# Stacking keys and queries of eight heads first, and turning the other eight heads' keys by DMA inside the attention body

### What is the reference?

```python
x = x + attn_a(layernorm(x))      # the change is in here
x = x + ffn(layernorm(x))
x = x + attn_b(layernorm(x))      # linear attention
x = x + ffn(layernorm(x))

def attn_a(x):                    # H, D = 16, 8
    q, k, v = split(x @ qkv_w.T + qkv_b)      # (H, N, D) each
    q, k = rope(q), rope(k)
    a = softmax(q @ k.T * D ** -0.5)
    return (a @ v) @ proj_w.T + proj_b
```

### Which lines change?

The keys and queries of chunk 0 are stacked for heads 0 to 7 only before the maxima begin: VectorE does the keys and the queries of chunk 0, GpSimd the keys of chunks 1 to 3. The keys of heads 8 to 15 are stacked by GpSimd in the body, all their repeats included, and turned by 32 DMA transposes; the maxima of units 4 and 5 wait for them chunk by chunk. GpSimd also stacks the remaining heads of the first queries, and the queries of chunks 1 to 3, later than before. TensorE makes the key products of all chunks ahead of most query and value products. The exponentials have a buffer of their own instead of the memory of the stacked keys. The diff is cut to its core.

```diff
-POOL_K = 2
-DVE_K = CHUNKS - POOL_K
+EARLY_HEADS = H // 2
...
+        probs = sb("probs", [P, PROBS, 512], F32)
         first_raw = sb("first_raw", [P, 3104 + 4 * 512], F32)
-        first = first_raw[:, 0:(4 + CHUNKS + POOL_K) * 512].rearrange("p (a t c) -> p a t c", t=TPC, c=C)
+        first = first_raw[:, 0:(2 + 2 * CHUNKS) * 512].rearrange("p (a t c) -> p a t c", t=TPC, c=C)
         qn = qn_raw[:, :].bitcast(BF16).rearrange("p (t h s) -> p t h s", t=NT, h=H)
         kn = kn_raw[:, :].bitcast(BF16).rearrange("p (t h s) -> p t h s", t=NT, h=H)
         kn_rows = kn_raw[:, :].bitcast(BF16).rearrange("p (t s) -> p t s", t=NT)
         qn_rows = qn_raw[:, :].bitcast(BF16).rearrange("p (t s) -> p t s", t=NT)
-        kraw, krot, ktmp, qtmp = (first[:, m] for m in range(4))
-        qraw, kraw_pool = first[:, 4:4 + CHUNKS], first[:, 4 + CHUNKS:]
-        probs = kn_raw[:, 0:PROBS * 512].rearrange("p (b n) -> p b n", b=PROBS)
+        qtmp, qraw = first[:, 0], first[:, 1:1 + CHUNKS]
+        half = EARLY_HEADS * D
+        krot, ktmp = first[:, 1 + CHUNKS, :, 0:half], first[:, 1 + CHUNKS, :, half:2 * half]
+        kraw = first[:, 2 + CHUNKS:]
...
-        start_keys = [("keys", 1, i) for i in range(CHUNKS - 1)]
-        EARLY = len(start_keys)
-        start_keys += [("keys", 1, CHUNKS - 1)] + [("keys", g, i) for g in range(2, QUADS) for i in range(CHUNKS)]
+        start_keys = [("keys", 1, i) for i in range(CHUNKS)]
...
+            def turn_other_keys(i):
+                sp.wait_ge(late_split, i + 1)
+                for g in range(QUADS // 2, QUADS):
+                    for t in range(i * TPC, (i + 1) * TPC):
+                        rows = kn_rows[:, t, SL * HQ * g:SL * HQ * (g + 1)]
+                        sp.dma_start_transpose(kb[:, 2 * g:2 * g + 2, t * P:(t + 1) * P], rows).then_inc(kdma_s[i], 16)
+            def queries_split(n):
+                return chunk_of(n) + 2 if n >= QUADS else 1
...
-                    sp.wait_ge(q_split, chunk_of(n + 2) + 1)
+                    sp.wait_ge(q_split, queries_split(n + 2))
                     turn_queries(qa, queries_s, n + 2)
+                if n < CHUNKS:
+                    turn_other_keys(n)
...
+            def rotate(z, i, m, heads, add_bias=True):
+                cols = slice(heads[0] * D, heads[1] * D)
+                nh = heads[1] - heads[0]
+                z = z[:, :, cols]
+                if add_bias:
...
+            def stack_q(i, heads=(0, H)):
+                pool.wait_ge(q_taken, i + 1)
+                rotate(qraw[:, i], i, 0, heads)
+                split(qraw[:, i], qn[:, i * TPC:(i + 1) * TPC], heads, (0, 8, S_C), (16, 24),
+                      S_C + 8).then_inc(q_split, 1)
+            def stack_early_k(i):
                 pool.wait_ge(k_taken, i + 1)
-                if i > DVE_K:
-                    pool.wait_ge(split_s, i)
-                z = kraw_pool[:, i - DVE_K]
-                link(rotate(z, i, 1))
+                rotate(kraw[:, i], i, 1, (0, EARLY_HEADS))
                 pool.wait_ge(split_s, i)
-                split(z, kn[:, i * TPC:(i + 1) * TPC], (0,), (8,), S_C).then_inc(split_s, 1)
+                split(kraw[:, i], kn[:, i * TPC:(i + 1) * TPC], (0, EARLY_HEADS), (0,), (8,), S_C).then_inc(split_s, 1)
+            def stack_other_k(i):
+                heads = (EARLY_HEADS, H)
+                rotate(kraw[:, i], i, 1, heads, add_bias=i > 0)
+                k = kn[:, i * TPC:(i + 1) * TPC]
+                link(split(kraw[:, i], k, heads, (0, 16), (8, 24), S_C))
+                pool.tensor_copy(k[:, :, EARLY_HEADS:, S_C + 8:S_C + 8 + D],
+                                 k[:, :, EARLY_HEADS:, 0:D]).then_inc(late_split, 1)
...
-            for i in range(DVE_K, CHUNKS):
-                stack_k(i)
-            for i in range(CHUNKS):
-                pool.wait_ge(qv_taken, 2 * i + 2)
+            for i in range(1, CHUNKS):
+                stack_early_k(i)
+            def add_value_bias(i):
+                pool.wait_ge(v_taken, i + 1)
...
+            add_value_bias(0)
+            add_value_bias(1)
+            pool.wait_ge(q_split, 1)
+            put_max(0)
+            add_value_bias(2)
+            add_value_bias(3)
+            pool.wait_ge(split_s, CHUNKS)
+            stack_other_k(0)
+            stack_other_k(1)
+            put_max(1)
+            stack_other_k(2)
+            stack_other_k(3)
+            put_max(2)
+            stack_q(0, (EARLY_HEADS, H))
             for i in range(1, CHUNKS):
-                pool.wait_ge(q_split, i)
-                if i == 1:
-                    pool.wait_ge(split_s, CHUNKS)
-                put_max(i - 1)
+                put_max(i + 2)
                 stack_q(i)
+            put_max(CHUNKS + 2)
...
-                k = kn[:, t, :, :]
+                k = kn[:, t, 0:EARLY_HEADS, :]
...
             apply_norm(0)
+            first_ht(0)
             apply_norm(1)
-            first_ht(0)
+            first_ht(1)
             apply_norm(2)
-            store_qv(0)
-            first_ht(1)
+            store_q(0)
+            first_ht(2)
+            store_k(1)
+            repeats(0)
             apply_norm(3)
-            store_qv(1)
-            first_ht(2)
+            first_keys(0)
+            store_k(2)
             first_ht(3)
-            repeats(0)
-            first_keys(0)
+            store_k(3)
             first_queries()
-            act.wait_ge(k_taken, DVE_K)
-            store_k(2)
-            store_qv(2)
-            repeats(1)
-            first_keys(1)
-            store_k(3)
-            store_qv(3)
-            repeats(2)
-            first_keys(2)
+            store_v(0)
+            for i in range(1, CHUNKS):
+                repeats(i)
+                first_keys(i)
+                store_q(i)
+                store_v(i)
...
+                if m == 0:
+                    for i in range(CHUNKS):
+                        act.wait_ge(kdma_s[i], 16 * TPC * QUADS // 2)
...
-            for i in range(2):
-                first_turn(i)
-                for part in range(3):
-                    qkv(i, part)
+            first_turn(0)
+            qkv(0, 0)
+            first_turn(1)
+            qkv(0, 1)
+            qkv(1, 0)
+            qkv(0, 2)
             first_turn(2)
+            qkv(2, 0)
             first_turn(3)
             first_keys(0)
+            qkv(3, 0)
             first_queries()
-            for part in range(3):
-                qkv(2, part)
...
+                if n in (QUADS, QUADS + 1) and t == 0 and pr == 0:
+                    pe.wait_ge(kdma_s[j], 16 * TPC * QUADS // 2)
...
-                if s == 0:
-                    first_keys(1)
-                    qkv(3, 0)
-                elif s == 1:
-                    qkv(3, 1)
-                    qkv(3, 2)
-                elif s == 2:
-                    first_keys(2)
-                elif s == 3:
+                if s < STEPS - 2:
+                    if s % UT == 0:
+                        qkv(s // UT + 1, 1)
+                        qkv(s // UT + 1, 2)
+                    else:
+                        first_keys(s // UT + 1)
+                elif s == STEPS - 2:
                     pe.wait_ge(k_taken, CHUNKS)
-                    pe.wait_ge(qv_taken, 2 * CHUNKS)
+                    pe.wait_ge(q_taken, CHUNKS)
+                    pe.wait_ge(v_taken, CHUNKS)
                     turn_next()
-                elif s <= 5:
                     turn_next()
-                    if s == 5:
-                        first_keys(3)
-                else:
+                elif s <= STEPS:
                     turn_next()
-                    if s >= 7:
-                        turn_next()
...
+            def stack_first_k():
+                dve.wait_ge(k_mm, 1)
                 dve.wait_ge(w1_s, 16)
-                if i >= 1:
-                    dve.wait_ge(q_split, 1)
                 bias = wcol("qkv_b", C, 2 * C).unsqueeze(1).broadcast_to([P, TPC, C])
-                dve.tensor_tensor(kraw, ps[:, B_K, :].rearrange("p (t c) -> p t c", t=TPC), bias,
+                dve.tensor_tensor(kraw[:, 0], ps[:, B_K, :].rearrange("p (t c) -> p t c", t=TPC), bias,
                                   ALU.add).then_inc(k_taken, 1)
-                dve.wait_ge(k_taken, i + 1)
-                rotate(kraw, i)
-                split(kn[:, i * TPC:(i + 1) * TPC], (0,), (8,), S_C).then_inc(split_s, 1)
+                dve.wait_ge(k_taken, 1)
+                rotate(kraw[:, 0, :, 0:EARLY_HEADS * D])
+                split(kn[:, 0:TPC], (0,), (8,), S_C).then_inc(split_s, 1)
...
-            stack_k(0)
+            stack_first_k()
             stack_first_q()
-            for i in range(1, DVE_K):
-                stack_k(i)
```

More of the change, by code:

```diff
@@ L234, in build @@
         k_mm = sem("k_products_ready")
-        qv_mm = sem("qv_products_ready")
+        q_mm, v_mm = sem("q_products_ready"), sem("v_products_ready")
         k_taken = sem("k_taken")
-        qv_taken = sem("qv_taken")
```

(96 more changed lines are left out.)

### What does the profiler show before the change?

How to read it: one execution, slowest core, us unless ns; L and a number is a source line. 1 busy time by engine, 2 the same in 40 slices (tenths; PEclk the granted TensorE clock), 3 DMA queues, 4 the chain that set the end, 5 groups by cost and what they waited for, 6 DMA issues and landing times. The chain is left out here.

```text
span 747.6 us, 18683 instructions
## 1 busy us (share of the span) xinstructions
PE 690.3 (92%) x7868; PEld 276.6 (37%) x7868; DVE 687.4 (92%) x827; ACT 631.3 (84%) x1159; POOL 158.1 (21%) x231
## 2 busy tenths in 40 slices
PE   3667999999999999999999999999999999997775
PEld 2534333333333333333333333333333333345664
DVE  5968999999999999999999999999999999776585
ACT  5656999999999999999999999999999999861045
POOL 6396562030003000300030003000300020211331
PEclk9878999999999999999999999999999999999897
DMA  4000000000000000000000000000000000000001
GB/s 123 7 2 15 16 16 16 15 16 16 16 16 15 16 16 17 16 15 16 16 16 16 16 16 16 16 16 15 16 16 16 16 15 9 10 1 1 1 0 57
DMA packets 41027, 12.81 MB, mean 17 GB/s; under 512 B 36464, under 2 KB 40688, under 8 KB 40944
## 3 DMA queue, kind: packets, MB, share of 16 engines
q1 hardware_dynamic: 40944, 11.62, 7.0%
HBM read 2.29 MB, written 1.05 MB: 4 GB/s over the span
## 5 line engine op out<-in xcount | busy, mean ns | idle before, releaser
L1182 DVE TENSOR_REDUCE mpart<-ps 128x2 f32<-128x1024 f32 x512 | 583.6, 1214 | 14.3 <-PE ps L780 14.2
L609 ACT ACTIVATE kn_raw<-ps 128x512 f32<-128x512 f32 x1024 | 554.2, 595 | 29.9 <-PE ps L845 10.5
L795 PE MATMUL ps<-kn_raw,vt 128*32 128x256 f32 x4096 | 327.5, 392 | 2.1 <-ACT kn_raw L598 2.1
L845 PE MATMUL ps<-qb,kb 64*128 64x256 bf16 x2048 | 203.6, 275 | 3.2 <-ACT kb L542 1.4
L780 PE MATMUL ps<-kb,qa 64*128 64x512 bf16 x1024 | 198.4, 385 | 4.8 <-DVE mpart L1182 3.7
L845 PEld LDWEIGHTS ps<-qb,kb 64*128 64x128 bf16 x2048 | 59.7, 94 | 215.5 <-ACT kn_raw L609 191.8
L795 PEld LDWEIGHTS ps<-kn_raw,vt 128*32 128x32 f32 x4096 | 80.8, 108 | 133.3 <-issue 72.8
L443 POOL CAST qn_raw<-negm 128x8 bf16<-128x8 f32 x32 | 7.0, 218 | 342.3 <-DVE negm L1194 342.3
L780 PEld LDWEIGHTS ps<-kb,qa 64*128 64x128 bf16 x1024 | 49.8, 93 | 51.8 <-DVE mpart L1182 10.6
L463 POOL TENSOR_TENSOR rsum<-first_raw,negone 128x32 f32<-128x32 f32 x7 | 38.0, 5434 | 98.6 <-ACT first_raw L589 98.6
L704 PE MATMUL ps<-kc,xn 128*128 128x128 f32 x64 | 11.7, 317 | 18.3 <-ACT xn L510 14.2
(11 more groups left out here) (119 smaller groups left out, 340.6 us busy)
## 6 DMA issues: line engine op xcount, KB each, us to landing
x<-x_dram SPq DMA_DIRECT2D x4, 256.0 KB, 6.4
qb<-qn_raw SPq DMA_TRANSPOSE x64, 2.4
out_dram<-x SPq DMA_DIRECT2D x4, 256.0 KB, 2.3
qa<-qn_raw SPq DMA_TRANSPOSE x62, 2.4
w<-w_dram SPq DMA_DIRECT2D x1, 641.0 KB, 7.8
w<-w_dram SPq DMA_DIRECT2D x1, 384.0 KB, 5.8
kc<-k_dram SPq DMA_DIRECT2D x1, 192.0 KB, 3.2
```

What stands on the lines that cost most here:

```text
L609: act.activation(probs[:, j % PROBS, :], ps[:, bank(key), :], ACT.Exp, scale=SCALE).then_inc(ring_used, 1)
L795: last = pe.matmul(ps[32 * h:32 * h + 32, B_OUT, cols], vt[:, 2 * s + half, HQ * quad_of(n) + h, :], probs[:, j % PROBS, half * QW:(half + ...
L845: last = pe.matmul(ps[:, bank(key), half * QW:(half + 1) * QW], kb[rows, 2 * quad_of(n) + h // 2, tile * P:(tile + 1) * P], qb[rows, n % 2 ...
L1182: dve.tensor_reduce(mpart[:, n % 2, t, 2 * pr:2 * pr + 2, j], ps[:, B_PAIR + 2 * pr:B_PAIR + 2 * pr + 2, :], AX.X, ALU.max).then_inc(pair_ ...
```

### How fast was the old version?

| | before |
|---|---|
| median of 3 runs | 748.54 us |
| profiled execution, its own time | 749.49 us |
| its span in the trace | 747.6 us |
| TensorE (matmul) busy | 690.3 us, 92% |
| VectorE busy | 687.4 us, 92% |
| ScalarE busy | 631.3 us, 84% |
| GpSimd busy | 158.1 us, 21% |

### What happened to the run time?

New time over old: 0.9974, so close to no change.

| | before | changed |
|---|---|---|
| median of 20 runs each | 747.45 us | 745.14 us |
| ratio, 95% interval | | 0.9974 (0.9963 to 0.9986) |
| span of the profiled execution | 747.6 us | 744.9 us |

The gain is real but small: 0.26%, about 2 us, where 13.5 us were forecast (735 us).

A forecast was written before the change was run, and what follows sets the result against it. VectorE's maxima, 2.28 us a step, were taken to fill the body, with TensorE as full. About 15 us gained at the start, less 1 to 2 us for late transposes, gave 735 us, range 730.5 to 741.

The forecast's parts named there:

- The start: Before the body: first maximum at about 28 us instead of 34.80, body starting near 55 us instead of 70.27.
- the 15 that were counted: Ahead of the body: about 15 us gained because the body starts near 55 us instead of 70.27.
- the term for the late transposes: Last eight key transposes, issued after unit 3's maximum, land around 115 to 118 us, wanted at about 116: 1 to 2 us lost.
- 2.4 us to landing each, partly overlapped: Pace assumed for the DMA transposes queued after unit 3's maximum (about 102 us), landing the last around 115 to 118 us.
- The strongest way to the other side: GpSimd's 27 us of late key stacks and the transposes delay unit 1's or 4's maxima over 17 us: 752 us; slower 0.03.

### Why was the prediction wrong?

It said faster, and the kernel is faster, but by 2.3 us (747.45 to 745.14 us) instead of 13.5. The attention is worked in 32 units of eight steps (four heads, half a chunk of queries each); for each step VectorE reduces the row maxima, which kept it busy for 568 of the body's 575 us before the change.

- **Main cause.** The maxima start earlier and VectorE is 11.2 us ahead when unit 0's maximum is complete (50.53 instead of 61.69 us). In unit 4 TensorE then waits 7.0 us for the DMA transposes of chunk 3's keys, and with the slow steps behind that wait VectorE stands idle for 9.07 us; after the last unit it is ahead by 0.2 us. With the same 32 transposes reordered so that unit 4's heads go first, the wait is gone and the kernel took 738.1 us: the body between the first and last unit's maximum took 575.2 us, as before the change (575.4), instead of 586.4.
- **The start was nearly right.** It was put at 28 us for the first maximum and 55 us for the body; the trace has 28.62 and 56.83. Of the 13.4 us by which the body's first scores come earlier, VectorE's maxima, which fill the body, keep 11.2, not the 15 that were counted (9.5 to 11.2 over the four kernels measured with this start).
- **The step that failed** is the term for the late transposes: 1 to 2 us were taken off, and the body lost 11.0, of which 9.07 stand at this one wait. The place was right: the last eight key transposes against the first step that needs them, the seventh of unit 4. Both ends of the sum were off, the landing more. It counted four query transposes and eight keys, 12 landed in 13 to 16 us, from the moment unit 3's maximum is there, taken as 102 us, to 115 to 118. The maximum was put at 107.06 us. SyncE, which issues all transposes, was not free then: it was busy with chunk 2's eight keys until 109.49, because they had waited behind unit 4's queries until 98.17. From 109.59 the twelve took 16 us to issue, to 125.54, and the product that waited for the last starts at 126.77; the wanted moment was 119.8 us, not 116. So about 5 us of the miss are the later maximum and 2.5 us the busy queue; the pace of the twelve gave only some 1 to 4 us, and the later wanted moment gave 3.8 back.
- **The pace behind it.** "2.4 us to landing each, partly overlapped" named the wrong one of two figures. SyncE spends about 1.25 us on issuing one transpose, and each lands some 1.2 us after that. This holds for a pair alone too: the kernel before issues its pairs in 2.46 to 2.56 us mostly. Eight in a row took 10.26 to 11.32 us, 1.28 to 1.42 us each. A transpose here moves 128 x 256 bf16, 65,536 bytes, so a row of them goes at 46 to 51 GB/s, while the transposes kept the 16 DMA engines busy for only 24% of the time (98 to 126 us). The Trainium skill gives an effective rate of 261 GB/s for DMA transposes with a non-contiguous middle dimension, measured on one kernel ("DMA: Bandwidth & Descriptors", section "Latency and other measured facts"). This trace stays far below that, and for this queue the measurement decides.
- **A cost that was left out.** While TensorE stood for those 7 us its granted clock fell to 0.50 (1.2 GHz), from 123 to 132 us; the slow products behind the wait added 1.87 us (0.76 + 0.75 + 0.36) of VectorE's idle time to the 7.20.
- **The strongest way to the other side** was named as late stacks and transposes that cost over 17 us. GpSimd's key stacks were not late: the last was done at 84.49 us, 30.8 us before its transposes were taken up. GpSimd's stack of unit 4's queries did hold SyncE for 3.4 us. The order of one queue, and what it costs to issue each entry, were enough.
- **A halfway step fits the cause, less well by time.** With only chunk 2's keys moved ahead of unit 4's queries, the wait for keys fell from 7.0 to 2.0 us, but those queries came 2.0 us late instead; the body took 582.7 us, 3.7 less than in the changed kernel, and the kernel 743.88 us.
- **The transposes cost the body nothing else.** With all 32 left out (heads 8 to 15 use the other heads' keys) the body took 576.0 us, against 575.2 with the transposes in good order. That kernel took 735.24 us, 2.9 less than the 738.1 of the good order; in the profiled executions the part behind the body alone was 3.8 us shorter (105.8 against 109.6).

What stays open: by the maxima alone the changed kernel should equal the one before within 0.2 us, and its profiled span is 2.7 us shorter. The other 2.5 us lie behind the last unit, 108.0 against 110.5 us, in code that the change leaves alone but for the buffer of the last exponentials. Over the five kernels that part took 105.8 to 110.5 us, in the order of its mean granted clock (0.97 for the shortest, 0.92 for the two longest), and three of the four kernels with the change stand at 108.0 to 110.5. So it is not shown that the measured 2.3 us are a lasting effect of the change, and that the kernel came out faster at all does not bear out the predicted gain. Two other orders were not tried. One is to issue the last eight keys before unit 3's maximum, which was possible as all were stacked at 84.49 us. The other is to give some of the transposes to a second queue: the Trainium skill warns that two transposing streams in flight at once can corrupt both destinations ("DMA: Bandwidth & Descriptors", section "Silent corruption: two transposing streams in flight at once"), and no run here shows it.

### What carries over to other kernels?

Work that leaves a full engine for a DMA queue has to be counted as a queue of its own: when each entry may start, what stands before it, how long the issuing of each takes and how much later it lands (two figures, not one), and when the first user wants it. Order such a queue by the moment of need and wait for the smallest part that the user needs: here half of the last eight transposes was for a unit that came 18 us later. A start gained in front of a long, evenly full body is kept only as far as the body's first new wait allows, so every such wait wants its own date on both sides.

### What was not expected of the hardware?

- SyncE issued DMA transposes of 65,536 bytes each, from SBUF to SBUF, at 1.28 to 1.42 us apiece in a row of eight, and at 1.23 us in a pair, while the 16 DMA engines were busy for 24% of the time; each is listed at 2.4 us (median) from issue to landing.
- A single stall of 7.01 us, in the middle of some 600 us of full work, took the granted clock to 0.50 until about 132 us, 5 us after the products had begun again; a half step then took 1.98 us (127.42 to 129.40) instead of 1.14. With chunk 2's keys moved ahead, two waits of only 2.0 us were each followed by at least 3 us at 0.50.
